# Value products of a batch in one lot over both query tiles, one step later, with TensorE's and ScalarE's order rebuilt

### Which function is being tuned?

```python
def attention(q_in, ctx):                       # layers 1, 2, 3
    Q, K, V = heads(q_in @ wq.T + bq), heads(ctx @ wk.T + bk), heads(ctx @ wv.T + bv)
    scores = einsum('bhqd,bhkd->bhqk', Q, K) / sqrt(8) + bias_or_mask
    attn = softmax(scores, axis=-1)
    out = einsum('bhqk,bhkd->bhqd', attn, V)    # the value products
    return merge_heads(out) @ wo.T + bo

x = x + tanh(g_xattn[l]) * attention(layernorm(x), ctx)
x = x + tanh(g_ffn[l]) * ffn_l(layernorm(x))    # l=0: 8 experts, top 2; 1: ternary weight; 2: 4 experts, fixed gates; 3: 8 experts, top 1
```

### What was edited?

`weigh_values` takes a batch instead of a unit: eight matmuls over 256 columns (both tiles) in place of twice eight over 128. It runs at the start of the next step, ahead of `turn_probs(2 * n, 0)`, instead of half at the end of its own step and half behind the next step's `queries`. On TensorE the transposes of normalised rows move ahead of `turn_probs(2 * n, 1)`, and `turn_outputs` ahead of `turn_heads`. On ScalarE the last exp of a step (`keep_probs(2 * n + 1, 1)`) moves ahead of the normalisation and of `scale_fetched`, `keep_keys` is split in two around it, and `keep_heads` moves behind `keep_probs(2 * n + 1, 0)`. The counts of `s_pv` follow: one per batch.

```diff
@@ -424,7 +424,7 @@
                 moe_sync(sp_)
 
             if LAST > 7:
-                sp_.wait_ge(s_pv, 2 * B * QT)
+                sp_.wait_ge(s_pv, 2 * B)
                 for e in range(E0):
                     sp_.dma_start(w1[:, e], ins["w13"][e]).then_inc(ld["ffn3"], 16)
                     sp_.dma_start(w2[:, e], ins["w23"][e].rearrange("(c p) h -> p c h", p=P)).then_inc(ld["ffn3"], 16)
@@ -1347,7 +1347,7 @@
             if r:
                 dve.wait_ge(ld["ffn3"], (2 * E0 + 1) * 16)
                 dve.wait_ge(s_t, 2 * NU)
-                dve.wait_ge(s_pv, NU)
+                dve.wait_ge(s_pv, NB)
             else:
                 dve.wait_ge(*q.x(NC))
                 dve.wait_ge(ld["ffn0"], (2 * (E0 + 1) + 1) * 16)
@@ -1763,19 +1763,18 @@
                     mm = nc.tensor.transpose(psT[:, i * P:(i + 1) * P], ring[:, u % NS, p * P:(p + 1) * P], ident[:])
                 mm.then_inc(s_t, 1)
 
-            def weigh_values(u):
-                n, qt = divmod(u, QT)
-                pe.wait_ge(s_pT, 2 * u + 2)
+            def weigh_values(n):
+                pe.wait_ge(s_pT, 4 * n + 4)
                 pe.wait_ge(s_free, turn["values", layer(n), n % B // 4] + 1)
-                if u == 0:
+                if n == 0:
                     pe.wait_ge(s_one, 2)
-                if qt == 0 and n:
+                else:
                     pe.wait_ge(s_on, n)
+                sums = psV.rearrange("p (t h q) -> p t h q", t=QT, h=2)
                 for half in range(2):
                     for r in range(4):
                         p = 4 * half + r
-                        at = (QT * qt + half) * P
-                        mm = nc.tensor.matmul(psV[32 * r:32 * r + 32, at:at + P], vals(layer(n), n % B, p), pT[:, qt, p, :],
+                        mm = nc.tensor.matmul(sums[32 * r:32 * r + 32, :, half, :], vals(layer(n), n % B, p), pT[:, :, p, :],
                                               start=True, stop=True, tile_position=(0, 32 * r))
                 mm.then_inc(s_pv, 1)
 
@@ -1832,22 +1831,24 @@
                     pe.wait_ge(*FF[0].ye(GROUPS[0]))
                 if logits_at(n) is not None and not quick(logits_at(n)):
                     logits(logits_at(n))
+                if 0 <= n - 1 < NB:
+                    weigh_values(n - 1)
                 if 0 <= n < NB:
                     turn_probs(2 * n, 0)
                 if 0 <= n + AHEAD < NB:
                     queries(n + AHEAD)
-                if 0 <= 2 * n - 1 < NU:
-                    weigh_values(2 * n - 1)
+                if query_norm(n - 1):
+                    norm_rows(("query", query_norm(n - 1)))
+                elif turn_ffn(n) is not None and not behind(turn_ffn(n)):
+                    norm_rows(("ffn", turn_ffn(n)))
                 if 0 <= n < NB:
                     turn_probs(2 * n, 1)
+                if query_norm(n - 1) and turn_ffn(n) is not None and not behind(turn_ffn(n)):
+                    norm_rows(("ffn", turn_ffn(n)))
+                if 0 <= n - 1 < NB:
+                    turn_outputs(n - 1)
                 if 0 <= n - 2 < NB:
                     turn_heads(n - 2)
-                if 0 <= n - 1 < NB:
-                    turn_outputs(n - 1)
-                if query_norm(n - 1):
-                    norm_rows(("query", query_norm(n - 1)))
-                if turn_ffn(n) is not None and not behind(turn_ffn(n)):
-                    norm_rows(("ffn", turn_ffn(n)))
                 if up_at(n) is not None:
                     four_up(up_at(n), n)
                 if 0 <= n < NB:
@@ -1870,8 +1871,6 @@
                     turn_probs(2 * n + 1, 1)
                 if 0 <= n - 2 < NB:
                     project(n - 2)
-                if 0 <= 2 * n < NU:
-                    weigh_values(2 * n)
                 if 0 <= n + AHEAD < NB:
                     scores(n + AHEAD)
 
@@ -1887,12 +1886,14 @@
 
         def stream_scalar(act):
 
-            def keep_keys(l, h):
-                act.wait_ge(s_full, turn["keys", l, h] + 1)
-                for j in range(GH):
+            def keep_keys(l, h, part):
+                if part[0] == 0:
+                    act.wait_ge(s_full, turn["keys", l, h] + 1)
+                for j in part:
                     op = nc.scalar.activation(keysof(l)[:, h * 8:h * 8 + 8, j, :], psB.rearrange("p (b k) -> p b k", b=8), ACT.Identity,
                                               bias=bkm[:, l - 1, j:j + 1], scale=hmask[:, j, 0:1])
-                op.then_inc(s_free, 1)
+                if part[-1] == GH - 1:
+                    op.then_inc(s_free, 1)
 
             def keep_values(l, g):
                 act.wait_ge(s_full, turn["values", l, g] + 1)
@@ -1905,7 +1906,7 @@
             def keep_probs(u, h):
                 act.wait_ge(s_t, 2 * u + h + 1)
                 if h == 0 and u > 1:
-                    act.wait_ge(s_pv, u - 1)
+                    act.wait_ge(s_pv, u // QT)
                 if h == 0 and u == 1:
                     for s in range(2):
                         act.wait_ge(s_st[0][s], GROUPS[0] // 2 * 16)
@@ -1918,7 +1919,7 @@
                 nc.scalar.activation(qTs[:, n % 2, :], psY[:, 0:S], ACT.Identity, bias=bqk[:, layer(n), 0:1]).then_inc(s_qT, 1)
 
             def keep_outputs(n):
-                act.wait_ge(s_pv, 2 * n + 2)
+                act.wait_ge(s_pv, n + 1)
                 if n:
                     act.wait_ge(s_oN, n)
                 nc.scalar.activation(oTs[:], psV, ACT.Copy).then_inc(s_oT, 1)
@@ -1975,29 +1976,31 @@
                     keep_outputs(n - 1)
                 if 0 <= n < NB:
                     keep_probs(2 * n, 1)
-                if 0 <= n - 2 < NB:
-                    keep_heads(n - 2)
                 if query_norm(n - 1):
                     keep_normed(("query", query_norm(n - 1)))
                 if turn_ffn(n) is not None and not behind(turn_ffn(n)):
                     keep_normed(("ffn", turn_ffn(n)))
                 if 0 <= n < NB:
                     keep_probs(2 * n + 1, 0)
+                if 0 <= n - 2 < NB:
+                    keep_heads(n - 2)
                 if behind(turn_ffn(n)):
                     keep_normed(("ffn", turn_ffn(n)))
                 if up_at(n) is not None:
                     for k in range(4):
                         four_relu(up_at(n), k)
                 if keys_at(n) and keys_at(n) != (1, 0):
-                    keep_keys(*keys_at(n))
+                    keep_keys(*keys_at(n), range(GH // 2))
                 if values_at(n):
                     keep_values(*values_at(n))
+                if 0 <= n < NB:
+                    keep_probs(2 * n + 1, 1)
+                if keys_at(n) and keys_at(n) != (1, 0):
+                    keep_keys(*keys_at(n), range(GH // 2, GH))
+                if combine_at(n) is not None:
+                    scale_fetched(combine_at(n))
                 if normalise_ffn(n) is not None and not quick(normalise_ffn(n)):
                     normalise(("ffn", normalise_ffn(n)))
-                if combine_at(n) is not None:
-                    scale_fetched(combine_at(n))
-                if 0 <= n < NB:
-                    keep_probs(2 * n + 1, 1)
                 if query_norm(n):
                     normalise(("query", query_norm(n)))
                 if quick(normalise_ffn(n)):
```

### Where does the old version spend its time?

How to read it: one execution, slowest core, us unless ns; L and a number is a source line. 1 busy time by engine, 2 the same in 40 slices (tenths; PEclk the granted TensorE clock), 3 DMA queues, 4 the chain that set the end, 5 groups by cost and what they waited for, 6 DMA issues and landing times.

```text
span 1063.2 us, 23492 instructions
## 1 busy us (share of the span) xinstructions
PE 920.2 (87%) x8395; PEld 748.4 (70%) x8395; DVE 730.1 (69%) x1618; ACT 640.2 (60%) x1496; POOL 631.6 (59%) x706
## 2 busy tenths in 40 slices
PE   2788888898898998778799899999999988768993
PEld 1566666676898987456676776777777776658993
DVE  6899998363477686578788885555555568836674
ACT  2666776433665666688677776555555566444662
POOL 0467676547772472888777574444444466636753
PEclk9899999999899999899899999999999999868997
DMA  8970000001432341000000000000500000022334
GB/s 237 329 231 2 1 2 2 1 28 52 120 91 60 92 116 41 24 26 24 10 3 1 2 2 2 2 1 2 164 17 2 1 2 2 27 56 62 94 95 146
DMA packets 76852, 57.64 MB, mean 54 GB/s; under 512 B 13603, under 2 KB 69539, under 8 KB 76548
## 3 DMA queue, kind: packets, MB, share of 16 engines
q1 hardware_dynamic: 70148, 42.59, 14.2%
q0 software_dynamic: 6592, 13.58, 4.2%
HBM read 35.30 MB, written 24.08 MB: 56 GB/s over the span
## 4 chain that ended last, share of the span: by engine, by line
PE 56%; POOL 14%; DVE 11%; issue 9%; ACT 6%; DMA 2%; SPq 1%; DVEq 0%; POOLq 0%; ACTq 0%
PE psS L1209 9%; PE psT L1763 6%; PE psO L1827 5%; PE psS L1819 5%; PE psO L1219 5%; PE psS L1219 4%; PE psO L1778 4%; PE psS L1752 3%; POOL sorted_x L1439 3%; POOL ring L847 3%; PE psO L1785 2%; PE psO L1718 2%; PE psM L1739 2%; POOL sorted_z L1452 1%; POOL lnr L890 1%
## 5 line engine op out<-in xcount | busy, mean ns | idle before, releaser
L2152 POOL TENSOR_TENSOR ring<-ring,mx 128x1024 f32<-128x1024 f32 x94 | 178.2, 1903 | 119.4 <-DVE mx L2029 118.7
L1912 ACT ACTIVATE pT<-psT 128x512 f32<-128x512 f32 x192 | 114.3, 595 | 134.1 <-PE psT L1763 134.0
L1266 ACT ACTIVATE pT<-psS,b1copy 128x128 f32<-128x128 f32 x468 | 133.4, 368 | 82.9 <-PE psS L1209 82.9
L1763 PE MATMUL psT<-ident,ring 128*128 128x128 f32 x768 | 125.3, 287 | 26.5 <-POOL ring L2152 14.5
L1209 PE MATMUL psS<-ring 128*128 128x128 f32 x936 | 129.9, 284 | 13.9 <-DVE ring L1324 7.8
L1763 PEld LDWEIGHTS psT<-ident,ring 128*128 128x128 f32 x768 | 88.2, 145 | 67.5 <-issue 35.6
L1209 PEld LDWEIGHTS psS<-ring 128*128 128x128 f32 x936 | 118.7, 199 | 17.1 <-issue 8.2
L2021 DVE TENSOR_TENSOR ring<-psS,bias 128x1024 f32<-128x1024 f32 x96 | 112.9, 1218 | 22.0 <-PE psS L1752 21.4
L2029 DVE TENSOR_REDUCE mx<-ring 128x16 f32<-128x1024 f32 x96 | 112.2, 1209 | 0.0
L1321 DVE COPY ring<-w 128x512 f32 x117 | 54.4, 465 | 56.0 <-PE psO L1219 30.2
L1414 POOL DMA_INDIRECT xrows<-sorted_y,rows x64 | 61.8, 966 | 50.9 <-DMA sorted_y<-pT 33.0
(11 more groups left out here) (304 smaller groups left out, 2105.3 us busy)
## 6 DMA issues: line engine op xcount, KB each, us to landing
w<-w_dram SPq DMA_DIRECT2D x34, 256.0 KB, 6.0
sorted_x<-late SPq DMA_DIRECT2D x18, 256.0 KB, 3.4
ring<-sorted_x SPq DMA_DIRECT2D x18, 256.0 KB, 2.9
sorted_y<-pT SPq DMA_DIRECT2D x17, 256.0 KB, 2.6
sorted_z<-blank_dram SPq DMA_DIRECT2D x2, 1584.0 KB, 9.8
ring<-sorted_z SPq DMA_DIRECT2D x12, 256.0 KB
xrows<-token_y SPq DMA_DIRECT2D x8, 256.0 KB, 3.5
ctxz<-ctxz_dram SPq DMA_DIRECT2D x1, 1056.0 KB, 5.9
```

Source lines behind the costliest of these rows:

```text
L1266: op = nc.scalar.activation(hs[:, j % 2, f, :], psS[:, j % 2, f * P:(f + 1) * P], func, bias=b1copy[:, j % 4, f:f + 1])
L1763: mm = nc.tensor.transpose(psT[:, i * P:(i + 1) * P], ring[:, u % NS, p * P:(p + 1) * P], ident[:])
L1912: nc.scalar.activation(pT[:, u % 2, 4 * h:4 * h + 4, :].rearrange("p a q -> p (a q)"), psT[:, :], ACT.Exp).then_inc(s_pT, 1)
L2152: nc.gpsimd.tensor_tensor(rows_, rows_, mx[:, u % 4, 0:NH].rearrange("p h -> p h ()").broadcast_to([P, NH, SK]), ALU.subtract).then_inc(s_ ...
```

### How fast was the old version?

| what | value |
|---|---|
| time, median of 3 runs | 1066.78 us (1065.4 to 1068.12) |
| span of the profiled execution | 1063.2 us |
| TensorE busy | 920.2 us (87%) |
| VectorE busy | 730.1 us (69%) |
| ScalarE busy | 640.2 us (60%) |
| GpSimd busy | 631.6 us (59%) |
| chain that ended last, TensorE's share | 56% |

### Did it help?

New time over old: 0.993, so faster.

The kernel after takes 1059.95 us (median of 4 runs, 1058.71 to 1060.52), the kernel before, run beside it, 1067.45 us (4 runs, 1065.4 to 1068.44). The ratio is 0.993, with a 95% interval from 0.9911 to 0.9948: 7.5 us faster.

What follows compares the result with a forecast made beforehand. The prediction took TensorE to bound the stream. Its terms, 7 + 5 + 3 - 3 - 2 = 10 us saved, gave 1057 us from 1067, range 1047 to 1065.

Steps and rivals of the forecast that it cites:

- the single lot: Value matmuls on TensorE: one 256-column lot takes 1.0 us against 1.14 a batch, gaining about 7 us in 48.
- fewer changes between tiled and full matmuls: TensorE, around the value matmuls: two changes between 32-wide and full matmuls saved, 0.1 us a batch, gaining 5 us.
- exp ahead of the normalisation: ScalarE's last exp of a step no longer stands behind the normalisation: 3 of TensorE's 7.6 us waiting won.
- new waits for exp: Between the two first halves of the probabilities, steps without a transposed chunk: 0.35 us in some ten steps, 3 us lost.
- stretches that other engines pace: Where VectorE and GpSimd set the pace, some 2 us of gain go unused.
- work taken off TensorE shortens the kernel nearly one for one, 48 times: Attention stream: TensorE is busy all 90 us from 650 to 740 us, so work removed there shortens the kernel.

### Why was the prediction right, and where its sum was wrong?

The forecast was 1057 us: from 1067, 7 us for the single lot, 5 for fewer changes between tiled and full matmuls and 3 for exp ahead of the normalisation, less 3 for new waits for exp and 2 for stretches that other engines pace. Measured were 1059.95 us, 7.5 us faster than before. The direction and nearly the size were right, but the size in good part by luck: the two largest terms showed on TensorE at about their size and yet gave nothing in the 14 regular steps beside layer 2's four experts, and the wait whose end made the gain was in no term.

**Main cause.** The gain is made where layer 1's ternary part runs beside the attention, 13 of the stream's 48 steps, which took 107.02 us before and 99.40 after. TensorE no longer stands there waiting for ScalarE to copy a transposed chunk of normalised rows: the transposes in front of the value projections lasted 0.85 us until those could start, and last 0.44 now. With the chunk moved early and the value products left in two lots, these 13 steps fell to 103.29 us, so the move by itself brings 3.7 of the 7.6 us. The other 3.9 us came only with the lot and the whole new order together, and no run divides them further. Over the whole kernel neither part gains by itself: with the chunk moved early alone it took 1070.28 us, with the value products in one lot and the order left alone 1075.63, against 1067.13 for the kernel before. With the lot alone, TensorE comes to the second half of the probabilities too soon and waits for exp: the query projection in front of it lasts 0.85 us instead of 0.43. After the change the chunk stands in that place.

**The price of the lot was right.** Estimated were 1.0 us for the lot of 256 columns, against 1.14 for two of 128; it takes 1.00. The Trainium skill, "TensorE: Matmul & The Clock Gate", Part 3 on packing small matmuls, says that matmuls that fill less than 128 rows or columns of the array can run in it at the same time, each with its own tile position. The trace agrees: 16 records of 379 ns (median) pass in 1.00 us, where two full-width records of 256 columns take 0.43 us.

**The saving from fewer changes of tiling came out at its size, but in another row.** Estimated was 0.1 us a step, from transposes that take 0.49 us behind a tiled lot and 0.43 elsewhere. These transposes hardly changed: the set that no longer stands behind a tiled lot takes 0.47 to 0.48 us where nothing holds it up. What became shorter is the query projection: 0.43 us in front of full-width transposes, 0.53 in front of value products. Heads and outputs together take 0.72 us instead of 0.79; neither borders on a tiled lot, and the cause is open. That is 0.17 us a step in all.

**The step that failed: that work taken off TensorE shortens the kernel nearly one for one, 48 times.** It holds only while nothing else is made to wait. In the 14 regular steps beside layer 2's four experts, 0.31 us of saving met a new wait: the transposes ahead of `turn_outputs` last 0.83 us instead of 0.48 until ScalarE's copy of the products is there, and 187.40 us became 187.71. The cause is ScalarE's order, not its load. In one such step, the copy's input was there when the lot ended, at about 654.5 us; ScalarE, idle for 0.98 us up to 655.11, then took exp and the copy of the queries first, and the products' copy began at 655.96. With that copy put at the head of ScalarE's step, the 14 steps took 181.91 us. The Trainium skill, "PSUM — Partial Sum Buffer", section "Engine vs sequencer instructions", calls ScalarE's queue strictly first in, first out; the trace agrees, since an input ready by 654.5 us was taken up at 655.96.

**Exp ahead of the normalisation gains nothing by itself.** 3 us were counted; ScalarE's new order alone took 1067.5 us against 1067.13 us for the kernel before. It may matter together with the lot: in the run with the lot and the old order of ScalarE, nine lots waited for exp, 11.3 us in all. In two of the longer steps of layer 1, TensorE waited 1.20 us each for exp behind ScalarE's copy of the keys before, and 1.25 us with ScalarE's order alone; after the change 0.77 us for normalised rows stand in their place. The lot and TensorE's new order with ScalarE's old one was not tried.

**The loss in new waits for exp came much as forecast.** The forecast was 0.35 us in some ten steps that have no chunk between the two halves of the probabilities, 3 us in all. Six such steps are found after; the query projection there lasts 0.85 us instead of 0.44, 2.5 us together.

**Where others set the pace, gains were lost, as forecast, and more than the 2 us counted.** In the first dozen steps the chain that ended last runs over GpSimd after the change; its shares by line between 430 and 527 us, after:

```profile
by line: POOL ring L2155 31.9%; POOL xrows L1414 30.4%; issue 16.6%; POOL x L2169 5.4%; POOL lnr L890 3.5%; DMA xrows<-sorted_y,rows 2.6%; DVE ring L2024 1.3%; ACT psO L1959 1.3%; DVE mx L2032 1.3%; PE psT L1763 1.1%; PE psO L1807 1.0%; POO
```

TensorE's largest items in it are 1.1 and 1.0%; in the same stretch before, its transposes of the probabilities alone had 12.2%. The 12th score lot starts at 526.70 us before and 527.15 after. At the end, the last score lot starts 9.0 us earlier than before, but the first matmul of the last experts only 5.5 (943.91 and 938.40 us), so 3.5 us are lost there. VectorE is busy for 22.1 of 23 us around these last steps and takes the lots up at its own pace: its addition of the bias there starts at 904.71 us before and 899.12 after, 5.6 earlier.

### What carries over to other kernels?

Merging small matmuls frees little by itself: what they stood between loses its cover, so ask what each freed gap was hiding, and put other work there. On an engine with a fixed order, a copy whose input is ready early should be issued at that point of the order; here the place of one copy was worth 0.41 us in each step beside the four experts, more than the 0.14 us of the merge itself, and under 0.1 us in the steps where the next wait took over. Read the gain by stretch: the same change was worth 0.49 us in one kind of step and nothing in the next. And before a piece of work is moved early, look in every kind of step at what it needs: moved alone, the transposes of normalised rows gained 3.7 us in one stretch and lost 7.7 in another.

### What did the runs show of the hardware?

Doubling the columns of a tiled lot of 16 records, from 128 to 256, raised its time from 0.57 to only 1.00 us, with each record's length going from 273 to 379 ns (medians). A full-width set takes about 0.1 us longer until the next can start when a tiled lot follows it: 0.53 against 0.43 us for the same query projection, and 0.53 against 0.44 for the transposes of a chunk of normalised rows when those stood in front of a lot. After a wait of 3.01 us, TensorE's granted clock was 0.50 (1.2 GHz), and the next five sets took 4.22 us where the same five took 2.54 at 1.00 (2.4 GHz).
